# A third batch with seven products throughout, and block sums of the weights on GpSimd

## The diff under test

The first full batch is now batch 2, so the half-way form of batch 2 goes away. GpSimd makes the block sums of W1 and W2, from two separate buffers for the halves of W2, and all eight expert maxima are taken in batch 1. The loads of W2's blocks move forward to batch 1. Cut to its core:

```diff
-FULL = 3
+FULL = 2
-Q_UNITS = (2, 2, 2, 2, 3, 2, 2)
 # unchanged: UNITS = (2,2,2,2,3,3,2); FULL_UNITS = ((1,2,2,2,3,1,1), (2,2,2,2,3,2,3))
...
             reload_w1(1)
             load_expert(1, 1, D)
+            reload_w2(0)
+            reload_w2(1)
             reload_w1(2)
...
-            load_expert(2, 0, 2 * D)
-            reload_w2(0)
-            reload_w2(1)
...
         @block.gpsimd
+            def add_s(d):
+                a11, a12, a22, a21 = (s_sum[:, k * BLOCK:(k + 1) * BLOCK] for k in range(4))
+                base = 4 * d
+                pool.wait_ge(w1_reloaded, 16 * d + 16)
...
+                nc.gpsimd.tensor_tensor(a22, a21, a22, ALU.add).then_inc(s_added, 1)
+                pool.wait_ge(s_added, base + 1)
+                nc.gpsimd.tensor_tensor(a21, a11, a21, ALU.subtract).then_inc(s_added, 1)
+                pool.wait_ge(s_added, base + 2)
+                nc.gpsimd.tensor_tensor(a11, a22, a11, ALU.subtract).then_inc(s_added, 1)
+                pool.wait_ge(s_added, base + 3)
+                nc.gpsimd.tensor_tensor(a12, a12, a11, ALU.subtract).then_inc(s_added, 1)
+            # add_w2_s(half): the same four on w2_s_sum[half]
+            add_s(0)
+            add_s(1)
+            load_all_e(0)
+            load_all_e(1)
+            add_w2_s(0)
+            load_all_e(2)
+            load_all_e(3)
+            add_s(2)
+            add_w2_s(1)
+            load_all_e(4)
+            load_all_e(5)
+            load_all_e(6)
+            add_s(3)
+            load_all_e(7)
...
         @block.vector
-            def add_s(d):
-            def add_w2_s(half):
...
-            add_s(0)
...
-            batch(1, 1, 1, sums=True)
-            batch(2, 0, 2, w2_s=True)
-            full_batch(3, 1, 2)
+            plain_batch(1, 1, 1)
+            full_batch(2, 0, 2)
```

More of the change, by code:

```diff
@@ L170, in build @@
         w1_reloaded = sem("w1_reloaded")
-        w2_reloaded = sem("w2_reloaded")
+        w2_reloaded = [sem(f"w2_reloaded{half}") for half in range(2)]
         w2_loaded = [sem(f"w2_loaded{d}") for d in range(D)]
@@ L285, in build @@
         s_sum = place(1, 1)
-        w2_s_sum = t_sum[:, :, :, :].rearrange("p a k n -> p (a k n)").rearrange("p (g k n) -> p g k n", g=2, k=4)
+        w2_s_sum = [home.rearrange("p (g k n) -> p g k n", g=2, k=4) for home in
+                    (t_sum[:, :, :, :].rearrange("p a k n -> p (a k n)"), place(0, 1))]
         def w2_raw(d):
@@ L515, in _ @@
             reload_x(2, 0, 3)
-            load_expert(2, 0, 2 * D)
-            reload_w2(0)
-            reload_w2(1)
[L519 to L526, removed]
             e = sp.value_load(idx[0:1, FULL:FULL + 1], min_val=0, max_val=E - 1)
             sp.wait_ge(residual_done, FULL - 1)
[L530 to L535, removed]
+            load_bias(e, 0)
+            full_batch(2, 0)
+            with sp.Fori(0, B // 2 - 2) as pair:
+                full_batch(2 * pair + 3, 1)
+                full_batch(2 * pair + 4, 0)
             full_batch(B - 1, 1, True)
@@ L548, in _, with add_w2_s, load_all_e @@
         def _(pool):
-            pool.wait_ge(w2_lo_done, D)
-            pool.wait_ge(e_loaded, 64)
-            for e in range(E):
+            def add_s(d):
+                a11, a12, a22, a21 = (s_sum[:, k * BLOCK:(k + 1) * BLOCK] for k in range(4))
+                base = 4 * d
+                pool.wait_ge(w1_reloaded, 16 * d + 16)
+                if d == 0:
+                    pool.wait_ge(w1_lo_done, D + 1)
+                nc.gpsimd.tensor_tensor(a22, a21, a22, ALU.add).then_inc(s_added, 1)
[5 more added lines that the diff above has]
+                nc.gpsimd.tensor_tensor(a12, a12, a11, ALU.subtract).then_inc(s_added, 1)
+            def add_w2_s(half):
+                a11, a12, a22, a21 = (w2_s_sum[half][:, :, k] for k in range(4))
+                base = 4 * half
+                pool.wait_ge(w2_reloaded[half], 16)
+                nc.gpsimd.tensor_tensor(a22, a21, a22, ALU.add).then_inc(w2_s_added, 1)
+                pool.wait_ge(w2_s_added, base + 1)
+                nc.gpsimd.tensor_tensor(a21, a11, a21, ALU.subtract).then_inc(w2_s_added, 1)
+                pool.wait_ge(w2_s_added, base + 2)
+                nc.gpsimd.tensor_tensor(a11, a22, a11, ALU.subtract).then_inc(w2_s_added, 1)
+                pool.wait_ge(w2_s_added, base + 3)
+                nc.gpsimd.tensor_tensor(a12, a12, a11, ALU.subtract).then_inc(w2_s_added, 1)
+            def load_all_e(e):
+                if e == 0:
+                    pool.wait_ge(w2_lo_done, D)
                 if e > 1:
@@ L609, in ht_split @@
                 if d % 2 == 0:
-                    if full(b) and not (first_full(b) and d == 0):
+                    if first_full(b) and d == 0:
+                        act.wait_ge(w2_s_lo_done, 2)
+                    else:
                         act.wait_ge(t_freed, 2 * (b - FULL) + d // 2)
@@ L649, in e_split @@
                 if not (isinstance(b, int) and b == 0):
[L651 to L654, removed]
+                    group_free(act, b - 1, d)
                 nc.scalar.activation(e_hi[:, d].rearrange("p c n -> p (c n)"), e_raw[:, d], ACT.Copy,
@@ L778, in full_batch @@
                 eh_split(b, 0)
+                if first_full(b):
+                    w2_s_split(1)
                 ht_split(b - 1, 1 - par, 3)
@@ L821, in full_batch, with plain_batch @@
                     x_split(b + 1, 1 - par, P6)
-            def batch(b, par, last=False, sums=False, w2_s=False):
+            def plain_batch(b, par):
                 keep(b, 0, 0)
                 h_split(b - 1, 1 - par, 3)
-                if isinstance(b, int) and b == 1:
-                    w2_split(3)
-                    e_split(0, 3)
+                w2_split(3)
+                e_split(b - 1, 3)
                 keep(b, 0, 1)
-                ht_split(b - 1, 1 - par, 3)
                 keep(b, 0, 2)
[L833 to L836, removed]
+                s_split(1)
                 gelus(b, par, 0)
@@ L845, in batch @@
                 e_split(b, 1)
-                ht_split(b, par, 0)
                 keep(b, 1, 2)
[L848 to L851, removed]
+                s_split(2)
                 gelus(b, par, 1)
@@ L860, in batch @@
                 residual(b, par)
-                ht_split(b, par, 1)
                 keep(b, 2, 2)
-                if sums:
-                    s_split(3)
+                s_split(3)
                 gelus(b, par, 2)
@@ L869, in batch @@
                 h_split(b, par, 2)
+                w2_s_split(0)
                 keep(b, 3, 1)
[L871 to L874, removed]
+                x_split(b + 1, 1 - par, P1)
+                x_split(b + 1, 1 - par, P2)
                 keep(b, 3, 2)
-                if not last:
-                    x_split(b + 1, 1 - par, P6)
+                x_split(b + 1, 1 - par, P6)
                 gelus(b, par, 3)
-                if not last:
-                    x_split(b + 1, 1 - par, P5)
-                    x_split(b + 1, 1 - par, P7)
+                x_split(b + 1, 1 - par, P5)
+                x_split(b + 1, 1 - par, P7)
                 last_gelus(b, par, 3)
-                if isinstance(b, int) and b == 1:
-                    x_split(b + 1, 1 - par, P4)
-                    x_split(b + 1, 1 - par, P3)
             act.wait_ge(ones_set, 1)
@@ L923, in _ @@
             e_split(0, 2)
[L924 to L930, removed]
+            plain_batch(1, 1)
+            full_batch(2, 0)
+            with act.Fori(0, B // 2 - 2) as pair:
+                full_batch(2 * pair + 3, 1)
+                full_batch(2 * pair + 4, 0)
             full_batch(B - 1, 1, True)
@@ L1084, in add_t @@
                     dve.wait_ge(x_loaded[1], 64)
[L1085 to L1088, removed]
+                elif first_full(b):
+                    dve.wait_ge(w2_s_lo_done, 1)
                 else:
@@ L1272, in finish @@
             def finish(b, par, o):
[L1274 to L1277, removed]
+                dve.wait_ge(plain_summed, OT * b + o + 1)
                 dve.wait_ge(residual_done, b + 1)
@@ L1499, in full_batch, with plain_batch @@
                     x_split(b + 1, 1 - par, P6)
-            def batch(b, par, loads=None, sums=False, w2_s=False):
+            def plain_batch(b, par, loads):
                 c11(b, 0)
                 h_split(b - 1, 3, 1 - par)
[L1506 to L1517, removed]
-                c22(b, 0)
[L1519 to L1524, removed]
+                w2_split(3)
+                e_split(b - 1, 3)
+                c22(b, 0)
+                s_split(1)
+                e_top(b)
                 c12(b, 0)
+                all_e_tops_of(0)
                 c11(b, 1)
@@ L1533, in batch @@
                 e_split(b, 1)
[L1534 to L1537, removed]
                 c22(b, 1)
-                if sums:
-                    all_e_tops_of(0)
-                ht_split(b, 0, par)
+                all_e_tops_of(2)
```

(122 more changed lines are left out.)

32 lines of the change are left out of this document (12 added, 20 removed).

## The program it belongs to

```python
B, N, IN, HID, OUT, PART, E = (16, 512, 512, 2048, 512, 128, 8)
h = gelu(x @ W1 + b1)                       # erf form, HID columns
shared = h @ W2 + b2                        # OUT - PART columns
expert = h @ We[indices] + be[indices]      # PART columns, expert of the batch
out = x + concatenate([shared, expert], -1)
```

## Where the time went without the edit

| | before |
|---|---|
| device time, median of 3 runs | 1208.23 us (1208.17 to 1208.86) |
| span of the profiled execution | 1206.8 us |
| time of the profiled execution itself | not given apart from the three runs; the span stands for it |
| TensorE (PE) busy, matmuls | 1200.5 us (99%), 10280 |
| VectorE (DVE) busy | 1063.2 us (88%) |
| ScalarE (ACT) busy | 767.4 us (64%) |
| GpSimd (POOL) busy | 4.5 us, 12 instructions |
| granted TensorE clock | 0.999 |
| one VectorE block sum of W1 or W2, 128x512 f32 (L1118 to L1124, L1238 to L1244) | 0.68 to 0.69 us |
| one VectorE maximum of an expert, 128x2048 f32 (L942) | 2.28 us |
| TensorE waiting, whole run | 1.2 us before the first matmul, 0.2 us on DVE, 0.2 us on ACT |

### Its profile

One profiled execution on the slowest core, in us unless ns is written; L12 is line 12 of the kernel. 1 busy time (PEld: TensorE's weight loads), 2 busy tenths in 40 slices (PEclk: granted clock), 3 DMA queues, 4 the chain that ended last, 5 costly groups with the idle time before them and its releaser, 6 DMA issues.

```text
span 1206.8 us, 26214 instructions
## 1 busy us (share of the span) xinstructions
PE 1200.5 (99%) x10280; PEld 1007.5 (83%) x10280; DVE 1063.2 (88%) x1401; ACT 767.4 (64%) x1027; POOL 4.5 (0%) x12
## 2 busy tenths in 40 slices
PE   9999999999999999999999999999999999999998
PEld 4456667778888888888888888888888888888887
DVE  7898888788989988899988989889899888999886
ACT  4666556576766667566765756767666675667653
POOL 0000000000000000000000000000000000000000
PEclk9999999999999999999999999999999999999999
DMA  7325522112131121211212022120301212012201
GB/s 312 107 70 222 219 83 71 36 36 71 36 106 36 35 70 50 90 35 35 71 68 70 35 72 67 35 70 35 104 35 35 70 44 95 35 35 70 71 36 36
DMA packets 38669, 87.66 MB, mean 73 GB/s; under 512 B 5856, under 2 KB 6112, under 8 KB 35680
## 3 DMA queue, kind: packets, MB, share of 16 engines
q1 hardware_dynamic: 37328, 78.41, 18.9%
q0 software_dynamic: 1152, 8.39, 1.9%
q10 hardware_dynamic: 144, 0.26, 0.1%
HBM read 70.27 MB, written 16.78 MB: 72 GB/s over the span
## 4 chain that ended last, share of the span: by engine, by line
PE 87%; DVE 3%; issue 1%; ACT 1%; DVEq 0%; ACTq 0%
PE banks L1677 14%; PE banks L1679 14%; PE banks L1678 14%; PE q_ps L1677 8%; PE q_ps L1679 8%; PE q_ps L1678 8%; PE out_ps L1679 7%; PE out_ps L1677 7%; PE out_ps L1678 7%; DVE h_ring L956 1%; ACT u L765 0%; DVE u L1269 0%; DVE w_sums L956 0%; DVE x_max L942 0%; DVE u L1157 0%
## 5 line engine op out<-in xcount | busy, mean ns | idle before, releaser
L1677 PE MATMUL banks<-x_hi,w_hi 128*128 128x256 f16 (+1 forms) x1704 | 467.0, 274 | 0.5 <-DVE u L1256 0.2
L1679 PE MATMUL banks<-x_hi,w_lo 128*128 128x256 f16 (+1 forms) x1704 | 467.0, 274 | 0.0
L1678 PE MATMUL banks<-x_lo,w_hi 128*128 128x256 f16 (+1 forms) x1704 | 467.0, 274 | 0.0
L956 DVE SCALAR_TENSOR_TENSOR h_ring<-u,scale,h_ring 128x1536 f16<-128x1536 f32 (+2 forms) x121 | 253.7, 2098 | 24.8 <-ACT h_ring L613 19.6
L733 ACT ACTIVATE kept<-banks 128x512 f32<-128x512 f32 x180 | 106.1, 589 | 165.0 <-PE banks L1679 165.0
L1677 PEld LDWEIGHTS banks<-x_hi,w_hi 128*128 128x128 f16 x1704 | 166.7, 98 | 29.8 <-ACT kept L733 1.0
L1678 PEld LDWEIGHTS banks<-x_lo,w_hi 128*128 128x128 f16 x1704 | 166.7, 98 | 27.1 <-issue 0.3
L1679 PEld LDWEIGHTS banks<-x_hi,w_lo 128*128 128x128 f16 x1704 | 166.7, 98 | 21.8
L765 ACT ACTIVATE u<-u,b_sb,undo 128x512 f32<-128x512 f32 x120 | 91.1, 806 | 101.2 <-DVE u L1269 101.2
L1677 PE MATMUL q_ps<-h_ring,w_hi 128*128 128x256 f16 (+1 forms) x504 | 144.2, 286 | 0.1
L1678 PE MATMUL q_ps<-h_ring,w_hi 128*128 128x256 f16 (+1 forms) x504 | 144.2, 286 | 0.0
(11 more groups left out here) (194 smaller groups left out, 2076.9 us busy)
## 6 DMA issues: line engine op xcount, KB each, us to landing
out_dram<-x_raw SPq DMA_DIRECT2D x62, 256.0 KB, 2.3
x_raw<-x_dram SPq DMA_DIRECT2D x60, 256.0 KB, 4.0
t_sum<-w2o_dram SPq DMA_DIRECT2D x26, 512.0 KB, 3.7
t_sum<-we_dram SPq DMA_DIRECT2D x26, 512.0 KB, 4.4
w_sums<-we_dram POOLq DMA_DIRECT2D x8, 1024.0 KB, 5.1
h_ring<-w_dram SPq DMA_DIRECT2D x5, 1024.0 KB, 8.9
e_raw<-we_dram SPq DMA_DIRECT2D x3, 1024.0 KB, 4.9
h_ring<-first_dram SPq DMA_DIRECT2D x2, 1024.0 KB, 5.8
```

Of the source, the lines that this page charges most:

```text
L956: return nc.vector.scalar_tensor_tensor(to, of, s, hi, ALU.mult, ALU.subtract)
L1677: nc.tensor.matmul(ps, hi, v_hi, start=start, stop=False, skip_group_check=True)
L1678: nc.tensor.matmul(ps, hi, v_lo, start=False, stop=False, skip_group_check=True)
L1679: return nc.tensor.matmul(ps, lo, v_hi, start=False, stop=stop, skip_group_check=True)
```

## Timing with the edit

Run time went up by 1.6%.

| | before | after |
|---|---|---|
| device time, median of 5 runs | 1208.59 us (1208.17 to 1208.86) | 1228.55 us (1226.54 to 1229.02) |
| ratio, 95% interval | | 1.0162 (1.0151 to 1.0173) |
| profiled execution: its time, its span | span 1206.8 us | 1229.02 us, span 1227.2 us |
| TensorE waiting, whole run | 1.6 us | 17.9 us |

The kernel became 20 us slower. The page of the kernel after begins as follows: the span, the busy time of each engine, and the granted clock of TensorE in 40 slices.

The account below looks back on a forecast made before the run. The prediction took TensorE to bound the kernel where the change acts. From 1208.2 us it took 2.4 us of TensorE work and a bit of the 0.3 us of gaps, giving 1205.8 us, range 1204.8 to 1209.0.

Parts of the forecast that it names:

- What the change saves: TensorE, batch 2's layer 2: a group falls from 9.76 to 9.17 us; four groups give 2.4 us.
- the sum: Whole run: 1208.2 us less 2.4 us of TensorE work and a bit of its gaps, giving 1205.8 us.
- The room of the sums: Batch 1, first step: about 3.1 us left before TensorE wants ScalarE's bank, so four GpSimd sums may take about 5.9 us.
- a little over 1 us for a sum: Batch 1, sums on GpSimd: expected price each, against 1.5 us allowed, so no halt of TensorE.
- The way to a slower time: GpSimd's sums take 2.5 us each, three batch 1 steps hold TensorE some 4 us each; near 1217 us; slower 0.17.
- VectorE's room: Batch 1's later steps: 8.3 us of sums traded for 5.6 us of other work; VectorE busy 67.38 of 75 us.
- 20 to 25 us of sums: Sums taken from VectorE, off TensorE's path; with smaller sum buffers worth at most the 0.3 us of gaps.

## Looking back

### Why the prediction was wrong

The prediction was 1205.8 us and the measured time 1228.55 us; the range ended at 1209.0.

**What the change saves was right.** The prediction said that the full third batch takes 2.4 us off TensorE. By the starts of TensorE's products the same stretch of batches 2 and 3 took 169.19 us before and 166.62 after, 2.57 us less.

**The main cause was not in the sum at all.** The prediction went through the sums that move to GpSimd, and weighed VectorE's work in batch 1 by its total. It never asked when the eight experts would be there to be read. In the kernel before, their maxima are spread over two batches and VectorE didn't wait for one of them. Now all must be done in batch 1, through two buffers: GpSimd issues a load, VectorE reads it, and only then may GpSimd load into that buffer again and make the sums that stand behind that load in its program. The sums delay the loads in turn: one load was issued at 123.96 us into a buffer that VectorE had read by 117.15 us, as GpSimd was summing until then. At 101 and at 129 us VectorE waited 4.6 and 4.8 us for a load, ScalarE waited 6.2 us for sums that came behind such a load, TensorE halted 2.1, 3.0 and 3.0 us behind these, and the four steps of batch 1, each about 19.5 us at TensorE's pace, took 21.9, 28.2, 22.8 and 25.5 us. With six of the eight loads left out and VectorE's work unchanged the kernel took 1221.3 us, 7.3 less. With all eight loads left out, and with them the wait of TensorE for the experts' common scale and the stalls of VectorE's loop, it took 1212.75 us: 15.8 of the 20 us came back, and leaving out the loop's stalls alone gave 3.0 of them. So the expert loads in turn with maxima and sums, and the scale that must follow in the same batch, are by difference about 12.8 us, the main cause; this takes it that the savings add. It includes what the clock cost: TensorE's granted clock was 0.83 over ten us after each of three halts, about 5 us in all (estimated as 0.17 of 30 us), and 1.00 in the windows read from 105 to 135 us with the loads left out. How the 12.8 us split between GpSimd's order and the crowded DMA engines was not isolated; putting the 2 MB of W2's blocks later moved the wait from the second step to the third and left the time at 1227.94 us.

**The first load was late because six transfers of 1 MB ran together.** Between 87 and 94 us the program issues batch 1's expert, the two halves of W2's blocks, two experts and W1's third group. From 95 to 105 us the DMA engines were busy 98% and moved 411 GB/s. Of the expert loads, the slowest took 17.6 us to land and the fastest 5.2. With W2's two loads put behind W1's third group, VectorE's wait for the first expert went.

**The wait for the scale was overlooked.** The total of x for batch 2 now stands behind the common scale, and TensorE halted 3.5 us for it; then its granted clock fell to 0.83 of full over ten us, with matmuls at half their rate. Without that chain the kernel took 1224.74 us, 3.8 less. The price hangs on the waits ahead of it: with W2's loads put later TensorE waited only 1.4 us for the scale, and the time was the same.

**The room of the sums was misread by one product.** This is the room that ScalarE has to split W1's sums and read TensorE's bank in the first step of batch 1. The prediction said that TensorE wants ScalarE's bank near 94.8 us, 3.1 us after it is read, so that four sums may take 5.9 us. It took the layer-1 product that TensorE starts at 89.56 us for the last but one of the step; it was the last one, P3. The next step's P1 starts at 92.17 us in the trace of before, so that the room was 0.5 us. The four sums took 8.9 us on GpSimd (80.59 to 89.46 us), started 4.3 us earlier than on VectorE, and ended 1.7 us later; TensorE halted 1.10 us. It also expected a little over 1 us for a sum: it is 1.27 us alone, but 1.6 to 3.2 us beside VectorE's splits, which have two inputs in SBUF. The Trainium skill, "GPSIMD Engine Reference", section "Elementwise — side-by-side cycle accounting", has a two-input add of 2048 elements take 1.96 times as long there as on VectorE. The trace is near it, for 512 elements: 1.27 against 0.69 us, 1.84 times. The Trainium skill, "SBUF — State Buffer", section "SBUF: two separate sides", has one of the two engines, when VectorE reads two inputs from SBUF, hold a shared pair of ports for a whole instruction while the other stands. The trace agrees: the sum that started at 119.48 us ended at 122.68, 3.20 us in all, and that is 1.13 us after VectorE's split ended at 121.55 us.

**The way to a slower time named slow sums, and was the wrong one.** It said 1217 us by sums of 2.5 us each in three steps. With the sums on GpSimd alone, in the kernel before, the time was 1212.19 us, 3.8 us slower; with W1's sums put back on VectorE, the changed kernel still took 1226.6 us.

**VectorE's room was weighed by sums of busy time.** The prediction had VectorE trade 8.3 us of sums for 5.6 us of other work in batch 1. With loads, scale and loop out of the way, batch 1 was still 6.3 us longer than before. The first step gives 1.7 us of that to GpSimd's sums. For the other 4.6 us there are two candidates. VectorE's splits took 5.8 us longer in all beside GpSimd's sums, so that most of what the move freed was lost again; and the maxima stand closer together. With W1's sums back on VectorE the same batch took 84.63 us, not 85.17, so neither is isolated. Also, the prediction put 20 to 25 us of sums on VectorE; the trace of before has 24 sums of 0.69 us, 16.5 us. As they were worth nothing in its sum, this changed nothing in the time forecast.

**The loop's jump back was not thought of.** VectorE's loop over pairs of batches now begins at batch 3 and lies elsewhere in its program. At each of five jumps back VectorE stood idle for 2.0 to 2.3 us, and the transfers of its instructions rose from 17 packets to 38. With two batches written out ahead of the loop, as before, the idle stretches went, the packets fell to 15 and the time by 3.0 us to 1225.6 us. The Trainium skill, "Runtime: NRT & Kernel Launch", section "Instruction fetch mechanics", says that a taken branch to a target outside the two pages held makes the engine fetch it before it goes on. The trace agrees: idle stretches and extra packets come and go together.

Put together, in the starts of TensorE's and VectorE's operations: 19.6 us lost in batch 1, 3.5 us at the loop's jumps, 2.6 us saved, 20.5 us in all against 20.4 us between the two spans.

### What to carry to other kernels

When reads of reloaded buffers are packed closer together (here eight 1 MB experts in one batch through two buffers, the main cause of the 20 us), write down for each when its load can be issued, when it lands and when its reader comes, and look for the ring in which reader and load release each other; the readers' busy time says nothing on that. Work moved to a free engine with an in-order program sits behind every wait in that program, and its price is its time beside its new neighbours, not alone. Where a chain has little room, count the room in named products, from one start to the next, before any price is put on it.

### What the runs showed of the hardware that was not expected

- Moving a loop within VectorE's program, with the same instructions in it, turned five idle stretches of 2.0 to 2.3 us on or off. Of those 10.5 us, 3.5 us reached the time.
- The contention with GpSimd goes both ways: two VectorE splits of 128x512 that take 1.41 us together took 3.78 us in the changed kernel while GpSimd was summing.
- TensorE's granted clock did not fall after every halt. After those that ended at 104.22 us (2.07 us long), at 120.81 us (3.02 us) and at 155.98 us (3.48 us) it was 0.83 over ten us (104 to 114, 120 to 130, 155 to 165), which is the lower level for a third of that time; after the one that ended at 133.44 us (2.96 us) it was 1.00 from 135 to 145 us. With the loop's start moved, TensorE halted 3.02 us up to 120.68 us as well, and the clock was 1.00 from 120 to 130 us.
- An expert load of 1 MB landed in 5.2 us with one more such load issued beside it (407 GB/s from 124.0 to 129.2 us), and in up to 17.6 us among six such transfers.
